# Test-time-training layer on eight cores: heads staggered in the gradient and apply stages, Newton-Schulz in groups of six

## The chip, the cores and the metric

One Trainium2 chip, all 8 cores. Each core runs the same program on its own 4096 tokens (two sequences of 2048) out of 32768, without talking to the others. The metric is the device time of the slowest core in microseconds (us).

## The reference, cut to what matters

Per sequence, after a layer norm, a token matrix `x` is projected to q, k, v for 16 heads of width 128 and to three learning rates per head. Per head three 128x128 weight matrices take one gradient step, each gradient is orthogonalized by five Newton-Schulz steps, and the new weights are applied to q. A feed-forward layer runs beside it on the same input; both are added to `x`.

```python
gate_before_act = w0b @ k_t
hidden_before_mul = w2b @ k_t
hidden = silu(gate_before_act) * hidden_before_mul
dhidden = w1b.swapaxes(1, 2) @ v_t
dgate_before_act = silu_backprop(dhidden * hidden_before_mul, gate_before_act)
dw1 = v_t @ (hidden.swapaxes(1, 2) * lr1)
dw0 = dgate_before_act @ (k * lr0)
dw2 = (dhidden * silu(gate_before_act)) @ (k * lr2)
...
for a, b, c in NS_COEFS:            # zeropower, each of dw0, dw1, dw2
    A = x @ x.swapaxes(1, 2)
    B = b * A + c * (A @ A)
    x = a * x + B @ x
...
w0b = _renorm(w0b + dw0, w0_norm)   # and w1b, w2b
o = (w1b @ (silu(w0b @ q_t) * (w2b @ q_t))).swapaxes(1, 2)
o = o * rsqrt(mean(o * o, axis=-1, keepdims=True) + 1e-05) * o_norm_w
```

## The kernel before

A small scheduler (`Sched`) takes instructions in program order. Each engine runs its own instructions strictly in that order; between engines, and between two instructions of one engine other than TensorE, semaphores enforce the hazards on named buffers. A PSUM bank is one buffer, and so is a whole SBUF slot such as `GH`. DMAs of the "sync" queue are issued by SyncE in program order as well: a store that waits for its data holds up every load written after it.

The program runs in stages, with all data in SBUF or HBM in between. Layer norm, the qkv projection (L448) and the feed-forward's gate and up matmuls (L542) come first; o-projection (L961) and the feed-forward's down matmul (L1007) come last. The change is in the three stages between, which loop over 32 items `hm` (2 sequences x 16 heads), here called heads:

- **Gradient stage, `p4a(hm)`, L609 to L728.** Each head has one of two sets of SBUF slots (`par[hm % 2]`) and three PSUM banks (`pb[3*(hm % 2)+i]`). Four loads on SyncE bring k and v, transposed (`KF`, `VF`) and plain (`KT`, `VT`). A forward loop over 16 token tiles takes two matmuls per tile (L650, L654) into one of two banks, `bank[sc % 2]`; VectorE evicts 256 columns with a scale (L659) and then ScalarE 128 columns (L662). Elementwise work on 128x2048 tiles follows: ScalarE sigmoid (L666), VectorE L668, GpSimd L670, L672, L674, VectorE L676, L678, L681, two tiny products (L684, L687), GpSimd L690 and L693 (k times learning rate, into `KF` and `KT`), VectorE L696. Then 6 x 16 accumulating matmuls (L709, L714) form the three gradients and their transposes, which VectorE (L719) and ScalarE (L722) copy out; VectorE squares and sums each gradient (L725).
- **Newton-Schulz stage, L768 to L807.** 5 steps over 96 matrices, with six PSUM banks and six scratch pairs in turn. Per matrix and step: matmul L776, VectorE scale L779, matmul L782, VectorE L785, four matmuls L788 to L798, ScalarE L802 writes the new X, VectorE L805 the new transposed X. They stand matrix after matrix. Ahead of the loop, 96 pairs of scalings (L756, L760).
- **Apply stage, `p4c(hm)`, L825 to L928.** Four sets of slots (`parc[hm % 4]`). Per head: SyncE loads transposed q (L845) and the old weights (L849); the new weights are normed (VectorE L851 to L870, ScalarE L858) and transposed (TensorE L875, VectorE L878); four 512-column pieces of both hidden matmuls (L882, L886), silu on ScalarE (L890), the product on VectorE (L893); 16 output matmuls (L900), each copied out by VectorE (L904); the square on GpSimd (L908), the sum on VectorE (L910), root and reciprocal (L913, L917), the scaling with it on VectorE (L920), the gain on GpSimd (L923), and the store on SyncE (L926).

The loops are plain:

```python
        for hm in range(P4_HM):
            p4a(hm)
...
        for hm in range(P4_HM):
            p4c(hm)
```

Of the kernel before, what the change touches and what calls it, by code (L numbers as in the profile page):

```python
# [211 lines left out]
def build_nc():  # L212
# [368 lines left out]
    if STAGE >= 4:  # L581
# [27 lines left out]
        def p4a(hm):  # L609
# [95 lines left out]
            nmB = ("KT", "HID", "KF")
            for j in range(3):
                _, A3, _, B3 = ops[j]
                for sc in range(16):
                    S.c("tensor", lambda e, sc=sc, j=j, A3=A3, B3=B3: e.matmul(  # L709
                        pbk[j][:, 0:128], A3[:, sc, :], B3[:, sc, :],  # L710
                        start=(sc == 0), stop=(sc == 15)),
                        reads=[bb[nmA[j]], bb[nmB[j]]], writes=[bank[j]])
                for sc in range(16):
                    S.c("tensor", lambda e, sc=sc, j=j, A3=A3, B3=B3: e.matmul(  # L714
                        pbk[j][:, 128:256], B3[:, sc, :], A3[:, sc, :],
                        start=(sc == 0), stop=(sc == 15)),
                        reads=[bb[nmA[j]], bb[nmB[j]]], writes=[bank[j]])
# [1 line left out]
                S.c("vector", lambda e, j=j, idx=idx: e.tensor_copy(  # L719
                    DWS3[:, idx, :], pbk[j][:, 0:128]),  # L720
                    reads=[], writes=[bank[j], b_dw[idx]])
                S.c("scalar", lambda e, j=j, idx=idx: e.activation(  # L722
                    XTS3[:, idx, :], pbk[j][:, 128:256], AF.Identity),
                    reads=[], writes=[bank[j], b_xt96[idx]])
# [42 lines left out]
        b_nsB = [ar1.buf() for _ in range(6)]  # L767
        for k, (a_k, b_k, c_k) in enumerate(NS_COEFS):  # L768
            cb2 = float(c_k / (b_k * b_k))
            for idx in range(NMAT):  # L770
# [1 line left out]
                bk = b_pb[bkn]
                pk = pb[bkn]
                xap = DWS3[:, idx, :]
                xtap = XTS3[:, idx, :]
                S.c("tensor", lambda e, pk=pk, xtap=xtap: e.matmul(  # L776
                    pk[:, 0:128], xtap, xtap, start=True, stop=True),
                    reads=[b_xt96[idx]], writes=[bk])
                S.c("vector", lambda e, pk=pk, bkn=bkn, b_k=b_k: e.tensor_scalar(  # L779
                    nsb[bkn], pk[:, 0:128], float(b_k), None, ALU.mult),  # L780
                    reads=[], writes=[bk, b_nsb[bkn]])
                S.c("tensor", lambda e, pk=pk, bkn=bkn: e.matmul(  # L782
                    pk[:, 128:256], nsb[bkn], nsb[bkn], start=True, stop=True),
                    reads=[b_nsb[bkn]], writes=[bk])
                S.c("vector", lambda e, pk=pk, bkn=bkn, cb2=cb2: e.scalar_tensor_tensor(  # L785
                    nsB[bkn], pk[:, 128:256], cb2, nsb[bkn], ALU.mult, ALU.add),
                    reads=[b_nsb[bkn]], writes=[bk, b_nsB[bkn]])
                S.c("tensor", lambda e, pk=pk, bkn=bkn, xap=xap: e.matmul(  # L788
                    pk[:, 256:384], nsB[bkn], xap, start=True, stop=False),
                    reads=[b_nsB[bkn], b_dw[idx]], writes=[bk])  # L790
                S.c("tensor", lambda e, pk=pk, k=k, xap=xap: e.matmul(
                    pk[:, 256:384], aI[:, k * 128:(k + 1) * 128], xap,
                    start=False, stop=True),
                    reads=[b_aI, b_dw[idx]], writes=[bk])
                S.c("tensor", lambda e, pk=pk, bkn=bkn, xap=xap: e.matmul(
                    pk[:, 384:512], xap, nsB[bkn], start=True, stop=False),
                    reads=[b_nsB[bkn], b_dw[idx]], writes=[bk])
                S.c("tensor", lambda e, pk=pk, k=k, xap=xap: e.matmul(  # L798
                    pk[:, 384:512], xap, aI[:, k * 128:(k + 1) * 128],
                    start=False, stop=True),  # L800
                    reads=[b_aI, b_dw[idx]], writes=[bk])
                S.c("scalar", lambda e, pk=pk, xap=xap: e.activation(  # L802
                    xap, pk[:, 256:384], AF.Identity),
                    reads=[], writes=[bk, b_dw[idx]])
                S.c("vector", lambda e, pk=pk, xtap=xtap: e.tensor_copy(  # L805
                    xtap, pk[:, 384:512]),
                    reads=[], writes=[bk, b_xt96[idx]])  # L807

        fence_c = tuple(S.cut())
        ar1.cur = ar1_mark  # L810
# [11 lines left out]
                bufs[k] = Buf(fence_c)  # L822
            parc.append((sl, sm, bufs))

        def p4c(hm):  # L825
# [8 lines left out]
            GHS = sl["GHS"]
            SIL = sl["SIL"]
            OS3 = sl["OS"].rearrange("p (a c) -> p a c", a=16)
            OSQ3 = sl["OSQ"].rearrange("p (a c) -> p a c", a=16)
# [36 lines left out]
            for j in range(3):  # L874
# [3 lines left out]
                S.c("vector", lambda e, j=j: e.tensor_copy(  # L878
                    WT3[:, j, :], pbt[:, 0:128]),
                    reads=[], writes=[b_pbt, bb["WT"]])  # L880
            for t in range(4):
                S.c("tensor", lambda e, t=t: e.matmul(  # L882
                    pbk[0][:, 0:512], WT3[:, 0, :], QF[:, t * 512:(t + 1) * 512],
# [10 lines left out]
                    GHS[:, t * 512:(t + 1) * 512], pbk[1][:, 0:512], 1.0,  # L894
                    SIL[:, t * 512:(t + 1) * 512], ALU.bypass, ALU.mult),
                    reads=[bb["SIL"]], writes=[bank[1], bb["GHS"]])
            for sc in range(16):
# [2 lines left out]
                S.c("tensor", lambda e, sc=sc, pk=pk: e.matmul(  # L900
                    pk[:, 0:128], GHS[:, sc * 128:(sc + 1) * 128], WT3[:, 1, :],
                    start=True, stop=True),
                    reads=[bb["GHS"], bb["WT"]], writes=[bk])
                S.c("vector", lambda e, sc=sc, pk=pk: e.tensor_copy(  # L904
                    OS3[:, sc, :], pk[:, 0:128]),
                    reads=[], writes=[bk, bb["OS"]])
# [185 lines left out]
```

How the kernel before makes its waits and increments, by code:

```python
                def body(e, ops_list=ops_list):  # L172
                    hw = {}
                    for op in ops_list:
                        for key in sorted(op["waits"]):
                            v = op["waits"][key]
                            if hw.get(key, 0) >= v:
                                continue
                            e.wait_ge(sem_of[key], v)
                            hw[key] = v
                        inst = op["fn"](e)
                        if op["kind"] == "d":
                            inst.then_inc(sem_of[self._key(op)], 16)
                        elif op["inc"]:
                            inst.then_inc(sem_of[self._key(op)], 1)
```

## Time and profile before

| what | us |
|---|---|
| runs of the kernel before: median of 2 (12082.09 to 12086.37) | 12084.23 |
| the profiled execution, its own time | 11763.48 |
| its span, core 6 (cores 11691.9 to 11761.8) | 11761.8 |
| gradient stage, 4990 to 6676 of the span | 1686 |
| 96 scalings ahead of Newton-Schulz, 6676 to 6708 | 32 |
| Newton-Schulz loop, 6708 to 8042 | 1334 |
| apply stage, 8042 to 9484 | 1442 |
| o-projection and down matmul, 9484 to the end | 2277 |

The stage bounds are the first and last instructions of the stages on core 6; all cores show the same granted TensorE clock, 0.773 of full speed on average. The profiled execution is 320.75 us shorter than the median of the runs. In the profile, a timeline row is one instruction or a run of the same ones: start, duration, engine, line, operation, and in brackets how long the engine sat idle before it and whose result ended that.

### The profile page before, as it was taken

The page shows a single profiled execution, that of the slowest core. Times are in us where ns is not written, and L with a number is a line of the kernel's source. Part 1 is how long each engine was busy: PE and PEld are TensorE (multiplying, and loading weights), DVE is VectorE, ACT ScalarE, POOL GpSimd, SP SyncE. Part 2 cuts the span into 40 slices and gives each one's busy share as a digit, 9 for nine tenths or more (in the row PEclk, how much of TensorE's full clock was granted, in tenths as well). Part 3 has the DMA queues.
Part 4 walks back from the last instruction along what each step waited for, and adds up shares of the span by engine and source line. Part 5 has one row for each costly group of instructions (what it writes and reads, how often), then busy time and mean ns, then how long its engine had stood idle before and what let it go on. Part 6 is the DMA issues. An engine that isn't in the chain of part 4 may idle for free.

```text
span 11761.8 us, 102005 instructions; the slowest of 8 cores (11691.9 to 11761.8 us)
## 1 busy us (share of the span) xinstructions
PE 6712.4 (57%) x32924; PEld 3141.8 (27%) x33443; DVE 2494.9 (21%) x5200; ACT 1184.6 (10%) x2482; POOL 1350.8 (11%) x581
## 2 busy tenths in 40 slices
PE   0099599990995999922222233332222145678889
PEld 0044244440442444411111122211000012233334
DVE  2121111110311111144444322223333310100000
ACT  2211100000111000011111200001111100000000
POOL 0000000000000000043434200001111100000000
PEclk9999799995997999955555555555555577989999
DMA  3433344448343444422122100000111156555555
GB/s 107 117 71 77 89 59 57 58 59 190 69 80 86 57 59 57 56 45 43 36 43 38 20 1 1 1 1 20 26 29 26 30 93 123 112 150 150 150 150 124
DMA packets 1285288, 810.88 MB, mean 69 GB/s; under 512 B 990496, under 2 KB 1146144, under 8 KB 1280416
## 3 DMA queue, kind: packets, MB, share of 16 engines
q0 software_dynamic: 513184, 276.72, 18.0%
q1 hardware_dynamic: 771584, 527.61, 16.6%
q8 instruction: 281, 4.60, 0.2%
q14 instruction: 239, 1.96, 0.1%
HBM read 667.73 MB, written 236.98 MB: 77 GB/s over the span
## 4 chain that ended last, share of the span: by engine, by line
PE 51%; DVE 13%; DMA 11%; issue 8%; POOL 6%; ACT 5%; SPq 4%; DVEq 1%; ACTq 0%; POOLq 0%
PE pb L542 20%; PE pb L448 11%; PE pb L1007 10%; DMA ar<-x_feat 4%; DMA ar<-x_tok 2%; DVE ar L659 2%; POOL ar L690 1%; DVE ar L676 1%; DMA ar<-wd_t 1%; DVE ar L785 1%; DVE ar L779 1%; SPq L430 1%; ACT ar L802 1%; PE pb L782 1%; DMA ar<-w_nat 1%
## 5 line engine op out<-in xcount | busy, mean ns | idle before, releaser
L542 PE MATMUL pb<-ar 128*128 128x512 bf16 x11038 | 2428.3, 380 | 263.0 <-DVE ar L554 246.6
L448 PE MATMUL pb<-ar 128*128 128x512 bf16 (+1 forms) x6533 | 1348.2, 366 | 927.7 <-DMA ar<-xn_h 892.7
L542 PEld LDWEIGHTS pb<-ar 128*128 128x128 bf16 x11264 | 1104.1, 98 | 1586.6 <-issue 263.9
L1007 PE MATMUL pb<-ar 128*128 128x512 bf16 x5519 | 1218.7, 381 | 209.7 <-DMA ar<-hdn_h 203.5
L448 PEld LDWEIGHTS pb<-ar 128*128 128x128 bf16 x6656 | 619.5, 99 | 1656.9 <-issue 939.2
L1007 PEld LDWEIGHTS pb<-ar 128*128 128x128 bf16 x5632 | 552.8, 98 | 875.5 <-issue 216.9
L709 PE MATMUL pb<-ar 128*128 128x128 bf16 x1536 | 139.4, 263 | 1010.5 <-POOL ar L693 1010.5
L961 PE MATMUL pb<-ar 128*128 128x512 bf16 x2007 | 509.7, 412 | 355.1 <-DVE ar L970 206.0
L554 DVE SCALAR_TENSOR_TENSOR ar<-pb,up_s_sb,ar 128x512 bf16<-128x512 f32 x352 | 248.0, 746 | 2150.9 <-PE pb L542 2150.9
L875 PE MATMUL pbt<-ident,ar 128*128 128x128 bf16 x96 | 25.4, 265 | 893.1 <-DVE ar L870 857.8
L782 PE MATMUL pb<-ar 128*128 128x128 bf16 x480 | 127.3, 265 | 604.2 <-DVE ar L779 604.2
L550 ACT ACTIVATE ar<-pb,gate_s_sb 128x512 bf16<-128x512 f32 x352 | 222.7, 684 | 2431.4 <-PE pb L542 2431.4
L709 PEld LDWEIGHTS pb<-ar 128*128 128x128 bf16 x1536 | 124.0, 121 | 1021.4 <-issue 1021.4
L908 POOL TENSOR_TENSOR ar<-ar 128x2048 bf16<-128x2048 bf16 x32 | 115.1, 3598 | 2348.8 <-DVE ar L904 2348.8
L961 PEld LDWEIGHTS pb<-ar 128*128 128x128 bf16 x2048 | 206.8, 104 | 657.7 <-issue 471.5
L1018 DVE SCALAR_TENSOR_TENSOR ar<-pb,down_s_sb,ar 128x512 f32<-128x512 f32 x128 | 96.1, 751 | 1314.6 <-PE pb L1007 1314.6
L474 ACT ACTIVATE ar<-pb 128x512 bf16<-128x512 f32 x384 | 229.2, 597 | 1429.9 <-PE pb L448 1420.3
L489 DVE TENSOR_TENSOR ar<-ar 128x512 bf16<-128x512 bf16 x256 | 108.8, 425 | 982.8 <-ACT ar L474 982.8
L527 POOL DMA_DIRECT2D ar<-wg_t x88 | 100.5, 1142 | 1788.7 <-PE pb L542 1788.7
L650 PE MATMUL pb<-w02t_sb,ar 128*128 128x256 bf16 x512 | 172.3, 343 | 228.8 <-DVE ar L659 134.8
L788 PE MATMUL pb<-ar 128*128 128x128 bf16 x480 | 127.7, 266 | 297.1 <-DVE ar L785 297.1
L659 DVE TENSOR_SCALAR ar<-pb,rk_sb 128x256 bf16<-128x256 f32 x512 | 247.5, 483 | 193.9 <-PE pb L654 134.9
(129 smaller groups left out, 5565.9 us busy)
## 6 DMA issues: line engine op xcount, KB each, us to landing
...
qkv_h<-ar SPq DMA_DIRECT2D x384, 128.0 KB, 1.8
...
```

The lines of the kernel that those rows point to most:

```text
L448: e.matmul(pb[bank][:, 0:width], xn3[:, a, tc * 128:(tc + 1) * 128], wq3[wslot][:, a, 0:width], start=(a == 0), stop=(a == 15)),
L474: S.c("scalar", lambda e, bank=bank, es=es: e.activation(ev_st[es], pb[bank][:, 0:512], AF.Silu), reads=[b_pb[bank]], writes=[b_ev[es]])
L542: e.matmul(pb[bank][:, 0:512], wv[:, a, :], xn3[:, a, tq * 1024 + t * 512: tq * 1024 + (t + 1) * 512], start=(a == 0), stop=(a == 15)),
L550: S.c("scalar", lambda e, of=of, es=es, gb=gb: e.activation(gtmp[es], pb[gb][:, 0:512], AF.Silu, scale=gate_s_sb[:, of:of + 1]), reads=[b_ ...
L554: S.c("vector", lambda e, of=of, es=es, ub=ub: e.scalar_tensor_tensor(htmp[es], pb[ub][:, 0:512], up_s_sb[:, of:of + 1], gtmp[es], ALU.mul ...
L650: S.c("tensor", lambda e, sc=sc, pk=pk: e.matmul(pk[:, 0:256], KF3[:, sc, :], w02t_sb3[:, h, :], start=True, stop=True), reads=[bb["KF"], ...
L659: S.c("vector", lambda e, sc=sc, pk=pk, u=u: e.tensor_scalar(GH3[:, sc, :], pk[:, 0:256], rk3[:, u, h:h + 1], None, ALU.mult), reads=[b_rk ...
L709: S.c("tensor", lambda e, sc=sc, j=j, A3=A3, B3=B3: e.matmul(pbk[j][:, 0:128], A3[:, sc, :], B3[:, sc, :], start=(sc == 0), stop=(sc == 15 ...
L782: S.c("tensor", lambda e, pk=pk, bkn=bkn: e.matmul(pk[:, 128:256], nsb[bkn], nsb[bkn], start=True, stop=True), reads=[b_nsb[bkn]], writes= ...
L788: S.c("tensor", lambda e, pk=pk, bkn=bkn, xap=xap: e.matmul(pk[:, 256:384], nsB[bkn], xap, start=True, stop=False), reads=[b_nsB[bkn], b_d ...
L961: S.c("tensor", lambda e, hh=hh, t=t, ws=ws: e.matmul(pb[t][:, 0:512], wo_b3[ws][:, hh, :], of3[:, hh, t * 512:(t + 1) * 512], start=(hh = ...
L1007: S.c("tensor", lambda e, a=a, t=t, ws=ws, bank=bank: e.matmul(pb[bank][:, 0:512], wdb3[ws][:, a, :], hb3[:, a, t * 512:(t + 1) * 512], st ...
```

## The change

The gradient stage is split: `p4a(hm)` keeps loads, forward loop and elementwise work, and `p4a_dw(hm)` takes the 96 gradient matmuls with their copies and sums. The loop writes `p4a(hm)` ahead of `p4a_dw(hm - 1)`. The forward loop goes over three banks. Newton-Schulz is written phase by phase for groups of six matrices. The apply stage is split after the weights' transposes into `p4c_pre(hm)` and `p4c_apply(hm)`, written as `p4c_pre(hm)`, `p4c_apply(hm - 1)`; the output matmuls fill a bank with four tiles, which one 512-column copy evicts; the scaling of L920 goes to GpSimd. No arithmetic is added or left out.

```diff
             for sc in range(16):
-                bk = bank[sc % 2]
-                pk = pbk[sc % 2]
+                bk = bank[sc % 3]
+                pk = pbk[sc % 3]
...
+        def p4a_dw(hm):
+            p = hm % 2
...
         for hm in range(P4_HM):
             p4a(hm)
+            if hm > 0:
+                p4a_dw(hm - 1)
+        p4a_dw(P4_HM - 1)
...
         for k, (a_k, b_k, c_k) in enumerate(NS_COEFS):
             cb2 = float(c_k / (b_k * b_k))
-            for idx in range(NMAT):
-                bkn = idx % 6
...
+            for g0 in range(0, NMAT, 6):
+                grp = list(range(g0, min(g0 + 6, NMAT)))
...
+                for idx in grp:
+                    bk, pk, bkn, xap, xtap = parts(idx)
+                    S.c("tensor", lambda e, pk=pk, xtap=xtap: e.matmul(
+                        pk[:, 0:128], xtap, xtap, start=True, stop=True),
+                        reads=[b_xt96[idx]], writes=[bk])
+                for idx in grp:
+                    bk, pk, bkn, xap, xtap = parts(idx)
+                    S.c("vector", lambda e, pk=pk, bkn=bkn, b_k=b_k: e.tensor_scalar(
+                        nsb[bkn], pk[:, 0:128], float(b_k), None, ALU.mult),
+                        reads=[], writes=[bk, b_nsb[bkn]])
...
-        def p4c(hm):
+        def p4c_pre(hm):
...
+        def p4c_apply(hm):
...
-            for sc in range(16):
-                bk = bank[sc % 2]
-                pk = pbk[sc % 2]
...
-                    OS3[:, sc, :], pk[:, 0:128]),
+            for scg in range(4):
+                bk = bank[scg % 2]
+                pk = pbk[scg % 2]
+                for si in range(4):
+                    sc = scg * 4 + si
...
+                S.c("vector", lambda e, scg=scg, pk=pk: e.tensor_copy(
+                    OS[:, scg * 512:(scg + 1) * 512], pk[:, 0:512]),
                     reads=[], writes=[bk, bb["OS"]])
...
-            S.c("vector", lambda e: e.tensor_mul(
+            S.c("gpsimd", lambda e: e.tensor_mul(
                 OS3, OS3, oss3[:, 2, :][:, :, None].broadcast_to([128, 16, 128])),
...
         for hm in range(P4_HM):
-            p4c(hm)
+            p4c_pre(hm)
+            if hm > 0:
+                p4c_apply(hm - 1)
+        p4c_apply(P4_HM - 1)
```

In the orders that follow, `ar` is the SBUF arena that holds all slots, `pb` a PSUM bank, and `x16` sixteen instructions in a row. Lines of the kernel after are its own: L728 and L734 are the copy and the sum that were L719 and L725.

VectorE at the start of the gradient stage, before, from the first head's elementwise work on:

```order
L687 TENSOR_TENSOR ar<-lr_sb,rk_sb 128x16
L696 TENSOR_TENSOR ar<-ar,lr_sb 128x2048
L719 CAST ar<-pb 128x128
L725 SCALAR_TENSOR_TENSOR ar<-ar 128x128
L719 CAST ar<-pb 128x128
L725 SCALAR_TENSOR_TENSOR ar<-ar 128x128
L719 CAST ar<-pb 128x128
L725 SCALAR_TENSOR_TENSOR ar<-ar 128x128
L659 TENSOR_SCALAR ar<-pb,rk_sb 128x256 x16
L668 TENSOR_TENSOR ar<-ar 128x2048
```

The same place after:

```order
L696 TENSOR_TENSOR ar<-ar,lr_sb 128x2048
L659 TENSOR_SCALAR ar<-pb,rk_sb 128x256 x16
L668 TENSOR_TENSOR ar<-ar 128x2048
L676 TENSOR_TENSOR ar<-ar 128x16x128
L678 SCALAR_TENSOR_TENSOR ar<-ar 128x2048
L681 TENSOR_TENSOR ar<-ar 128x2048
L684 TENSOR_TENSOR ar<-lr_sb,rk_sb 128x16
L687 TENSOR_TENSOR ar<-lr_sb,rk_sb 128x16
L696 TENSOR_TENSOR ar<-ar,lr_sb 128x2048
L728 CAST ar<-pb 128x128
L734 SCALAR_TENSOR_TENSOR ar<-ar 128x128
L728 CAST ar<-pb 128x128
```

The three copies and sums of a head have moved behind the elementwise work of the head after it. They still stand between one head's L696 and the next head's evictions (L659), but they belong to the head before.

VectorE in the Newton-Schulz loop, before (`pb` is the matrix's bank), three matrices:

```order
L779 TENSOR_SCALAR ar<-pb 128x128
L785 SCALAR_TENSOR_TENSOR ar<-pb,ar 128x128
L805 CAST ar<-pb 128x128
L779 TENSOR_SCALAR ar<-pb 128x128
L785 SCALAR_TENSOR_TENSOR ar<-pb,ar 128x128
L805 CAST ar<-pb 128x128
```

After, from the last scaling ahead of the loop on, two groups of six:

```order
L768 TENSOR_SCALAR ar<-ar 128x128 x96
L795 TENSOR_SCALAR ar<-pb 128x128 x6
L806 SCALAR_TENSOR_TENSOR ar<-pb,ar 128x128 x6
L835 CAST ar<-pb 128x128 x6
L795 TENSOR_SCALAR ar<-pb 128x128 x6
L806 SCALAR_TENSOR_TENSOR ar<-pb,ar 128x128 x6
L835 CAST ar<-pb 128x128 x6
```

What stood once per matrix stands six times in a row, each time on another bank.

SyncE's queue at the start of the apply stage, before (q load, weight load, store):

```order
L845 DMA_TRANSPOSE ar<-qkv_h 128x2048
L849 DMA ar<-w_nat 128x3x128
L926 DMA onrm_h<-ar 128x16x128
L845 DMA_TRANSPOSE ar<-qkv_h 128x2048
L849 DMA ar<-w_nat 128x3x128
```

After:

```order
L866 DMA_TRANSPOSE ar<-qkv_h 128x2048
L870 DMA ar<-w_nat 128x3x128
L866 DMA_TRANSPOSE ar<-qkv_h 128x2048
L870 DMA ar<-w_nat 128x3x128
L966 DMA onrm_h<-ar 128x16x128
L866 DMA_TRANSPOSE ar<-qkv_h 128x2048
L870 DMA ar<-w_nat 128x3x128
L966 DMA onrm_h<-ar 128x16x128
```

The loads run one head ahead; from the third head on, each pair of loads still stands behind a store.

## Rows read from the trace of the kernel before

**Rows 1.** Busy time by stage, core 6: stretch, its length, engines, clock, DMA.

```profile
4990.00:6676.00 1686.00, 452.51 (x4097) 304.08 (x4097) 693.62 (x1025) 228.01 (x642) 677.70 (x160) 0.56 0.21 40
6708.00:8042.00 1334.00, 458.59 (x2873) 268.13 (x2873) 373.96 (x1438) 132.68 (x479) 0.00 (x0) 0.50 0.00 1
8042.00:9484.00 1442.00, 294.73 (x848) 85.59 (x864) 494.59 (x1184) 171.98 (x256) 244.58 (x64) 0.50 0.13 28
9484.00:11761.00 2277.00, 1728.38 (x7526) 759.60 (x7680) 184.59 (x256) 0.00 (x0) 170.06 (x96) 0.90 0.58 135
```

**Rows 2.** Timeline, one head of the gradient stage: start, duration, engine, instruction, idle before.

```profile
5783.96 1.07 DVE L659 TENSOR_SCALAR ar<-pb,rk_sb 128x256 bf16<-128x256 f32 x2
...
5797.50 1.90 ACT L666 ACTIVATE ar<-ar 128x2048 bf16<-128x2048 bf16 x1
...
5808.95 4.05 POOL L674 TENSOR_TENSOR ar<-ar 128x2048 bf16<-128x2048 bf16 x1
5809.16 4.91 DVE L676 TENSOR_TENSOR ar<-ar 128x2048 bf16<-128x2048 bf16 x1 [8.36 <-POOL ar L672]
...
5818.10 2.28 DVE L696 TENSOR_TENSOR ar<-ar,lr_sb 128x2048 bf16<-128x2048 bf16 x1
5818.33 5.52 POOL L690 TENSOR_TENSOR ar<-ar 128x2048 bf16<-128x2048 bf16 x1 [5.34 <-DVE ar L687]
5824.00 3.61 POOL L693 TENSOR_TENSOR ar<-ar 128x2048 bf16<-128x2048 bf16 x1
...
5831.74 0.29 DVE L719 CAST ar<-pb 128x128 bf16<-128x128 f32 x1 [11.35 <-PE pb L709]
...
5832.14 0.29 DVE L725 SCALAR_TENSOR_TENSOR ar<-ar 128x128 bf16<-128x128 bf16 x1
...
5836.03 1.07 DVE L659 TENSOR_SCALAR ar<-pb,rk_sb 128x256 bf16<-128x256 f32 x2
```

**Rows 3.** DMA issues of the gradient stage: queue, count, median us to landing.

```profile
ar<-qkv_h SPq DMA_TRANSPOSE x63, 5.9
```

**Rows 4.** Timeline, one matrix of the Newton-Schulz loop.

```profile
7300.03 0.31 PE L798 MATMUL pb<-aI,ar 128*128 128x128 bf16 x1
...
7300.49 0.28 ACT L802 ACTIVATE ar<-pb 128x128 bf16<-128x128 f32 x1 [2.49 <-PE pb L776]
7301.01 0.29 DVE L805 CAST ar<-pb 128x128 bf16<-128x128 f32 x1 [1.40 <-ACT ar L802]
7301.21 0.28 DVE L779 TENSOR_SCALAR ar<-pb 128x128 bf16<-128x128 f32 x1
...
7301.64 0.27 PE L782 MATMUL pb<-ar 128*128 128x128 bf16 x1 [1.19 <-DVE ar L779]
7302.08 0.29 DVE L785 SCALAR_TENSOR_TENSOR ar<-pb,ar 128x128 bf16<-128x128 f32 x1 [0.59 <-PE pb L782]
...
7302.52 0.27 PE L788 MATMUL pb<-ar 128*128 128x128 bf16 x1 [0.61 <-DVE ar L785]
```

**Rows 5.** Timeline, one head of the apply stage, from store to store.

```profile
8705.97 0.40 SPq L926 DMA_DIRECT2D onrm_h<-ar  x1
...
8719.71 0.27 PE L875 MATMUL pbt<-ident,ar 128*128 128x128 bf16 x1 [0.55 <-DVE ar L878]
...
8720.52 0.59 PE L882 MATMUL pb<-ar 128*128 128x512 bf16 x1 [0.55 <-DVE ar L878]
...
8728.11 0.69 DVE L893 SCALAR_TENSOR_TENSOR ar<-pb,ar 128x512 bf16<-128x512 f32 x1 [0.93 <-PE pb L886]
...
8736.42 3.60 POOL L908 TENSOR_TENSOR ar<-ar 128x2048 bf16<-128x2048 bf16 x1 [30.63 <-DVE ar L904]
...
8744.52 2.29 DVE L920 TENSOR_TENSOR ar<-ar 128x2048 bf16<-128x2048 bf16 x1
8746.96 4.04 POOL L923 TENSOR_TENSOR ar<-ar,gam 128x2048 bf16<-128x2048 bf16 x1 [6.94 <-DVE ar L920]
...
8751.18 0.40 SPq L926 DMA_DIRECT2D onrm_h<-ar  x1
```

More of the change, by code:

```diff
@@ L699, in p4a @@
                 reads=[b_lr], writes=[bb["HID"]])
-            ops = ((sl["DGA"], DGA3, sl["KT"], KT3),
-                   (sl["VT"], VT3, sl["HID"], HID3),
-                   (sl["DB2"], DB23, sl["KF"], KF3))
+        def p4a_dw(hm):
+            p = hm % 2
+            sl, sm, bb = par[p]
+            bank = [b_pb[3 * p + i] for i in range(3)]
+            pbk = [pb[3 * p + i] for i in range(3)]
+            KF3 = sl["KF"].rearrange("p (a c) -> p a c", a=16)
+            KT3 = sl["KT"].rearrange("p (a c) -> p a c", a=16)
+            VT3 = sl["VT"].rearrange("p (a c) -> p a c", a=16)
+            HID3 = sl["HID"].rearrange("p (a c) -> p a c", a=16)
+            DGA3 = sl["DGA"].rearrange("p (a c) -> p a c", a=16)
+            DB23 = sl["DB2"].rearrange("p (a c) -> p a c", a=16)
+            ops = ((DGA3, KT3), (VT3, HID3), (DB23, KF3))
             nmA = ("DGA", "VT", "DB2")
@@ L706, in p4a @@
             for j in range(3):
[L707 removed]
+                A3, B3 = ops[j]
                 for sc in range(16):
[L709 to L711 removed]
+                    S.c("tensor", lambda e, sc=sc, j=j, A3=A3, B3=B3, pbk=pbk:
+                        e.matmul(pbk[j][:, 0:128], A3[:, sc, :], B3[:, sc, :],
+                                 start=(sc == 0), stop=(sc == 15)),
                         reads=[bb[nmA[j]], bb[nmB[j]]], writes=[bank[j]])
                 for sc in range(16):
[L714 to L716 removed]
+                    S.c("tensor", lambda e, sc=sc, j=j, A3=A3, B3=B3, pbk=pbk:
+                        e.matmul(pbk[j][:, 128:256], B3[:, sc, :], A3[:, sc, :],
+                                 start=(sc == 0), stop=(sc == 15)),
                         reads=[bb[nmA[j]], bb[nmB[j]]], writes=[bank[j]])
                 idx = hm * 3 + j
[L719 removed]
+                S.c("vector", lambda e, j=j, idx=idx, pbk=pbk: e.tensor_copy(
                     DWS3[:, idx, :], pbk[j][:, 0:128]),
                     reads=[], writes=[bank[j], b_dw[idx]])
[L722 removed]
+                S.c("scalar", lambda e, j=j, idx=idx, pbk=pbk: e.activation(
                     XTS3[:, idx, :], pbk[j][:, 128:256], AF.Identity),
@@ L769, in build_nc @@
             cb2 = float(c_k / (b_k * b_k))
-            for idx in range(NMAT):
-                bkn = idx % 6
[L772 to L807, printed above, removed]
@@ new lines, in build_nc, with parts @@
+            for g0 in range(0, NMAT, 6):
+                grp = list(range(g0, min(g0 + 6, NMAT)))
+                def parts(idx):
+                    bkn = idx % 6
+                    return (b_pb[bkn], pb[bkn], bkn,
+                            DWS3[:, idx, :], XTS3[:, idx, :])
+                for idx in grp:
[8 more added lines that the diff above has]
+                        reads=[], writes=[bk, b_nsb[bkn]])
+                for idx in grp:
+                    bk, pk, bkn, xap, xtap = parts(idx)
+                    S.c("tensor", lambda e, pk=pk, bkn=bkn: e.matmul(
+                        pk[:, 128:256], nsb[bkn], nsb[bkn], start=True, stop=True),
+                        reads=[b_nsb[bkn]], writes=[bk])
+                for idx in grp:
+                    bk, pk, bkn, xap, xtap = parts(idx)
+                    S.c("vector", lambda e, pk=pk, bkn=bkn, cb2=cb2:
+                        e.scalar_tensor_tensor(
+                            nsB[bkn], pk[:, 128:256], cb2, nsb[bkn],
+                            ALU.mult, ALU.add),
+                        reads=[b_nsb[bkn]], writes=[bk, b_nsB[bkn]])
+                for idx in grp:
+                    bk, pk, bkn, xap, xtap = parts(idx)
+                    S.c("tensor", lambda e, pk=pk, bkn=bkn, xap=xap: e.matmul(
+                        pk[:, 256:384], nsB[bkn], xap, start=True, stop=False),
+                        reads=[b_nsB[bkn], b_dw[idx]], writes=[bk])
+                    S.c("tensor", lambda e, pk=pk, k=k, xap=xap: e.matmul(
+                        pk[:, 256:384], aI[:, k * 128:(k + 1) * 128], xap,
+                        start=False, stop=True),
+                        reads=[b_aI, b_dw[idx]], writes=[bk])
+                for idx in grp:
+                    bk, pk, bkn, xap, xtap = parts(idx)
+                    S.c("tensor", lambda e, pk=pk, bkn=bkn, xap=xap: e.matmul(
+                        pk[:, 384:512], xap, nsB[bkn], start=True, stop=False),
+                        reads=[b_nsB[bkn], b_dw[idx]], writes=[bk])
+                    S.c("tensor", lambda e, pk=pk, k=k, xap=xap: e.matmul(
+                        pk[:, 384:512], xap, aI[:, k * 128:(k + 1) * 128],
+                        start=False, stop=True),
+                        reads=[b_aI, b_dw[idx]], writes=[bk])
+                for idx in grp:
+                    bk, pk, bkn, xap, xtap = parts(idx)
+                    S.c("scalar", lambda e, pk=pk, xap=xap: e.activation(
+                        xap, pk[:, 256:384], AF.Identity),
+                        reads=[], writes=[bk, b_dw[idx]])
+                for idx in grp:
+                    bk, pk, bkn, xap, xtap = parts(idx)
+                    S.c("vector", lambda e, pk=pk, xtap=xtap: e.tensor_copy(
+                        xtap, pk[:, 384:512]),
+                        reads=[], writes=[bk, b_xt96[idx]])
@@ L829, in p4c @@
             sl, sm, bb = parc[p]
-            bank = [b_pb[3 * (p % 2) + i] for i in range(2)]
-            pbk = [pb[3 * (p % 2) + i] for i in range(2)]
-            u0 = half * 16
             QF = sl["QF"]
[L834 to L837, printed above, removed]
             WT3 = sl["WT"].rearrange("p (a c) -> p a c", a=3)
@@ L880, in p4c @@
                     reads=[], writes=[b_pbt, bb["WT"]])
+        def p4c_apply(hm):
+            half = hm // H
+            h = hm % H
+            p = hm % 4
+            sl, sm, bb = parc[p]
+            bank = [b_pb[3 * (p % 2) + i] for i in range(2)]
+            pbk = [pb[3 * (p % 2) + i] for i in range(2)]
+            u0 = half * 16
+            QF = sl["QF"]
+            GHS = sl["GHS"]
+            SIL = sl["SIL"]
+            OS = sl["OS"]
+            OS3 = sl["OS"].rearrange("p (a c) -> p a c", a=16)
+            OSQ3 = sl["OSQ"].rearrange("p (a c) -> p a c", a=16)
+            WT3 = sl["WT"].rearrange("p (a c) -> p a c", a=3)
             for t in range(4):
@@ L896, in p4c @@
                     reads=[bb["SIL"]], writes=[bank[1], bb["GHS"]])
-            for sc in range(16):
-                bk = bank[sc % 2]
-                pk = pbk[sc % 2]
[L900 to L904, printed above, removed]
-                    OS3[:, sc, :], pk[:, 0:128]),
+            for scg in range(4):
[3 more added lines that the diff above has]
+                    sc = scg * 4 + si
+                    S.c("tensor", lambda e, sc=sc, si=si, pk=pk: e.matmul(
+                        pk[:, si * 128:(si + 1) * 128],
+                        GHS[:, sc * 128:(sc + 1) * 128], WT3[:, 1, :],
+                        start=True, stop=True),
+                        reads=[bb["GHS"], bb["WT"]], writes=[bk])
+                S.c("vector", lambda e, scg=scg, pk=pk: e.tensor_copy(
+                    OS[:, scg * 512:(scg + 1) * 512], pk[:, 0:512]),
                     reads=[], writes=[bk, bb["OS"]])
```

1 line of the change is left out of this document (removed).

## The prediction

> **What bounds the kernel now.** I read the busy time by stage first [rows 1]. In the three stages that the change touches no engine is near full: in the gradient stage VectorE and GpSimd each work about 690 of 1686 us, in the Newton-Schulz loop PE shows 459 of 1334 us, in the apply stage VectorE 495 of 1442 us. So each is bound by a chain that hands work from engine to engine, and the timelines show which. In the last stage PE is busy for 1728 of 2277 us; the change does not touch it, nor the 4990 us ahead.
>
> The reader is to see three chains. In the gradient stage one head lasts 5783.96 to 5836.03, 52.1 us, from the first eviction to that of the next head [rows 2]: 13.5 us of forward loop, 22.9 us of elementwise work (5797.50 to the end of L696 at 5820.38), then 15.7 us in which VectorE does almost nothing, because GpSimd finishes L690 and L693, PE then does 96 matmuls, and the next forward loop stands behind them on PE. In Newton-Schulz [rows 4] a matrix goes PE, VectorE, PE, VectorE, PE, and the engines wait for each other: 1334 / 480 = 2.78 us per matrix and step. In the apply stage [rows 5] a head is one serial chain from store to store, 45.2 us: SyncE issues the next head's loads only after the store, which waits for GpSimd.
>
> **The change part by part.** The profiled execution took 11763.5 us, 1.7 more than its span; I sum against it.
>
> *Gradient stage.* Three parts of the 52.1 us move.
> (a) Forward loop. 16 tiles in 13.54 us (5783.96 to 5797.50) are 0.85 us per tile; with two banks a bank's round trip is 1.7 us. Three banks would give 0.57, but VectorE needs 0.59 for each eviction when nothing else holds it (two take 1.07 with 0.48 for the last) [rows 2]. So 15 x 0.59 plus about 0.75 for the last tile and the handover, 9.6 us: 3.9 less.
> (b) The elementwise 22.9 us stay. PE now does the earlier head's 96 matmuls beside them, which costs nothing: all their inputs were finished during the forward loop.
> (c) The 15.7 us after L696 shrink. The forward loop of the next head no longer waits for L690, L693 and 96 matmuls, only for its banks, which the earlier head's three copies free. A copy and its sum take 0.40 + 0.37 us (5831.74 to 5832.14, then 0.29 and a read of 0.08), so three pairs would take 2.3 us. But they now fall onto L690 and L693, where VectorE and GpSimd hold each other up: L676 started 0.21 us after GpSimd's L674, took 4.91 us, and ended 1.1 us after L674 did; L690 started while L696 ran and took 5.52 us where L693 took 3.61 [rows 2]. Both pairs are instructions with two SBUF inputs, as the sum is (gradient times gradient). So I let the first sum (ready at 5820.9) wait for L690's end at 5823.85, the second for L693's at about 5827.8, and the third end at about 5829.0: 8.6 us instead of 15.7, 7.1 less.
> The bounds are 2.3 us (no waiting) and 9.2 us (the copies wait too). I take 8.6, since the sum is nearest to L676. That is 41.1 us per head, 11.0 less, over 31 steps 341 us (no waiting: 17.3 less, 536 us).
>
> The Trainium skill ("SBUF — State Buffer", section "Who interferes with whom") says that a VectorE instruction with two SBUF inputs contends with a GpSimd instruction that reads SBUF, that the later one blocks fully, and that VectorE instructions with at most one SBUF input do not contend outside certain modes. The trace agrees for L676 and L690; that the copy and the eviction, which read PSUM, stay free is shown by no row here. By that rule the sum is the 341 us above, and it speaks against this change: it gives back 195 us of what the new order frees.
>
> *Newton-Schulz.* All 18 VectorE instructions of a group now stand in three rows of six. The handovers, start to start [rows 4]: VectorE to PE 0.43 (7301.21 to 7301.64), PE to VectorE 0.44, last matmul to ScalarE 0.46, ScalarE to VectorE 0.52. Two VectorE instructions that do not depend on each other start 0.20 apart (L805, L779); their duration is 0.29; a dependent pair starts 0.40 apart [rows 2]. I take 0.25 a step, midway between the first two, because each now carries more waits. One period: copies of the last group at 0 to 1.25, scales 1.50 to 2.75 (their matmuls follow the copies by 0.43 and are ready), L785's successors 3.00 to 4.25, PE reads the last at 4.68, the first matrix's last matmul about 0.3 later (matmuls run about 0.1 apart), ScalarE 5.44, the first copy 5.96. So 6.0 us per group instead of 16.7; 80 groups are 480 us, 854 less. Bounds: a step of 0.20 gives 5.4 us and 432, 902 less; one of 0.40 gives 8.5 us and 680, 654 less. The 96 scalings ahead stay.
>
> *Apply stage.* The split hides no load: SyncE's queue is store, q load, weight load, store, so loads still wait for a store, the weights' preparation still waits for them, and it stands ahead of the earlier head's apply on VectorE and PE. The 13.7 us from store to the last transpose [rows 5] stay on the chain. What changes per head:
> - the matmuls follow the last transpose directly instead of its copy: 0.6 less (8719.98 to 8720.52), in 31 heads 19;
> - the output copies: from 8728.80 to GpSimd's start at 8736.42, 7.6 us for 16; now four of the width of L893 (0.69) and 0.10 between, 0.9 ahead of the first and 0.15 behind the last, 4.2 us: 3.4 less;
> - L920, 2.29 on VectorE, becomes a GpSimd product. Before shows none of this shape alone but L693 with 3.61 [rows 2]; less one handover, 1.3 more. At most L690's 5.52, 3.2 more. VectorE is idle then, so I take L693.
> 32 x 2.1 is 67 us. The last apply needs no loads and no preparation and starts under the tail of the one before: 22 less. The first stands behind a second preparation: 6 more. Together 102 us (41 at L690's duration).
>
> The sum: 341 + 854 + 102 = 1297 us; 11763.5 - 1297 = 10466 for the profiled execution. The runs shown lie 320.75 us above that execution, and no row says where. I add it whole: 10787 us. In proportion (12084.23 / 11763.48) it would be 10752.
>
> **The rivals.**
> - *VectorE does not wait for GpSimd.* The sums are short and might slip between L690 and L693; but L676's row shows a wait to the end. 195 us less: 10592.
> - *The Newton-Schulz step is 0.40 us.* For it: the instructions carry waits for two or three semaphores. Against it: they are six apart from what they depend on, and L805 to L779 took 0.20. 200 us more: 10987.
> - *Late loads.* The slots of head h+1 are free only when the 96 matmuls of h-1 are done, now only after h's forward loop; before they were loaded a head ahead. The matmuls take at most the 8.4 us between L693's end and the next eviction, then two transposed loads of 5.9 us [rows 3]: 20 us after L666 starts, and the forward loop needs them 24 us or more after it. If each took 11 us, 10 us per head would show, 310 in all: 11097.
> - *The runs carry no extra 321 us.* Then 10466.
> - *Slower: the clock of the last stage.* It was granted 0.90 of the full clock on average over 2277 us, after stages at 0.50 [rows 1]. If PE, busier in Newton-Schulz than before, were then held at the lower of its levels (1.2 of 2.4 GHz), the last stage would take 2277 x 0.90 / 0.50 = 4099, 1822 more: 12609. It decides once about 71% of that stretch (1297 of 1822) runs at the lower level. Against it: the apply stage ahead of it works as thinly as before.
>
> **How the numbers follow.** Forecast 0.52; no waiting for GpSimd 0.18; slow step 0.11; late loads 0.07; no extra 0.10; slower clock 0.02. The predicted time is 10787 us. The range runs from 10450 (no extra, or no waiting with a step of 0.20: 10592 - 48, and a PE clock that rises in Newton-Schulz below that) to 11060 (a step of 0.40 and L690's duration for the new product: 10987 + 61). What lies beyond, late loads, the clock and a sum of all gains without the 321 us, holds about 0.15. A measurement of this kernel can tell about 2% from no change. Faster by over 2%: 0.97; within 2%: 0.01; slower by over 2%: 0.02.
>
> **What would show it right or wrong.** In the timeline of the gradient stage heads follow each other every 41 us; the sums show durations of some 3 us each against 0.29, or 35 us and short sums if I am wrong; evictions start 0.59 apart. In Newton-Schulz six like instructions stand in a row on VectorE, 0.25 apart, and groups follow each other every 6.0 us. In the apply stage stores lie 42 to 43 us apart with the loads straight behind each store; if loads land during the earlier head's apply, I read the queue wrongly, and the stage is far shorter. Late loads would show as PE's forward matmuls waiting for a DMA. The prediction is wrong if the last stage lasts longer than 2277 us, or if a stage saves less than half of its term.

## The result, and the profile after

The changed kernel takes 10753.57 us in the median of 12 runs (10343.33 to 11182.3), the kernel before 12076.45 us (10 runs, 11957.33 to 12641.61); the ratio on record is 0.8535, 95% interval 0.8382 to 0.8688. In most runs of either kernel the cores of one die or both are granted less TensorE clock than the rest and take longer; where no core was, the kernel before took 11727.38 us (measured beside the last experiments) and the changed one 10343.33 and 10347.46, a ratio of 0.882, which lies above that interval because all ten runs of the kernel before are longer than 11950. Against 10343.33 and 10347.46 the predicted 10787 us is 4% too long, and the range, which began at 10450, lies above both. That 10787 is near the median is luck: the median lies 410 us above the shortest run, and the sum had added 320.75 us that are no part of the kernel.

The view of the cores in the profiled execution, span and mean granted clock (1.000 would be the upper level, 2.4 GHz):

```profile
core 1: 10351.8 us, clock 0.821
die 0 (median of its cores): 10346.8 us, clock 0.820
die 1 (median of its cores): 10494.9 us, clock 0.805
```

I read the profile after on core 1, on die 0, and compare with core 1 of before (span 11711.6 us). From the first and last instructions of each stage on that core:

| stage | before, us | after, us | saved | forecast |
|---|---|---|---|---|
| gradient (first L650 to last L714, now L724) | 1681.8 | 1302.0 | 380 | 341 |
| scalings and Newton-Schulz (to the last L805, now L835) | 1367.9 | 463.4 | 904 | 854 |
| apply (to the last store) | 1410.7 | 1304.5 | 106 | 102 |
| from the last store to the end | 2258.6 | 2290.3 | -32 | 0 |

The busy time by stage, core 1 after, answers to [rows 1]:

```profile
4990.00:6296.00 1306.00, 465.75 (x4097) 296.45 (x4097) 872.75 (x1025) 228.45 (x642) 677.99 (x160) 0.58 0.27 52
6328.00:6757.00 429.00, 396.10 (x2844) 255.73 (x2844) 309.23 (x1428) 105.42 (x479) 0.00 (x0) 0.74 0.01 2
6757.00:8062.00 1305.00, 235.59 (x864) 81.41 (x864) 360.74 (x770) 172.22 (x256) 359.99 (x96) 0.50 0.13 30
8062.00:10352.00 2290.00, 1735.35 (x7680) 759.18 (x7680) 184.56 (x256) 0.00 (x0) 170.06 (x96) 0.90 0.58 134
```

In the Newton-Schulz loop VectorE is now busy 309 of 429 us; in the gradient stage its busy time rose from 694 to 873 us with no work added. The timeline of one head of the gradient stage says why, and answers to [rows 2]:

```profile
5699.09 4.05 POOL L674 TENSOR_TENSOR ar<-ar 128x2048 bf16<-128x2048 bf16 x1
5699.30 4.91 DVE L676 TENSOR_TENSOR ar<-ar 128x2048 bf16<-128x2048 bf16 x1 [8.38 <-POOL ar L672]
...
5708.24 2.28 DVE L696 TENSOR_TENSOR ar<-ar,lr_sb 128x2048 bf16<-128x2048 bf16 x1
5708.46 5.52 POOL L690 TENSOR_TENSOR ar<-ar 128x2048 bf16<-128x2048 bf16 x1 [5.33 <-DVE ar L687]
5710.44 0.28 DVE L728 CAST ar<-pb 128x128 bf16<-128x128 f32 x1
5710.83 3.31 DVE L734 SCALAR_TENSOR_TENSOR ar<-ar 128x128 bf16<-128x128 bf16 x1
...
5714.13 3.61 POOL L693 TENSOR_TENSOR ar<-ar 128x2048 bf16<-128x2048 bf16 x1
5714.45 3.43 DVE L734 SCALAR_TENSOR_TENSOR ar<-ar 128x128 bf16<-128x128 bf16 x1
...
5718.20 0.29 DVE L734 SCALAR_TENSOR_TENSOR ar<-ar 128x128 bf16<-128x128 bf16 x1
5718.42 9.37 DVE L659 TENSOR_SCALAR ar<-pb,rk_sb 128x256 bf16<-128x256 f32 x16
...
5739.73 4.91 DVE L676 TENSOR_TENSOR ar<-ar 128x2048 bf16<-128x2048 bf16 x1 [8.37 <-POOL ar L672]
```

The reader is to see two sums of 3.31 and 3.43 us that end when GpSimd's L690 and L693 end, and a third, with GpSimd idle, of 0.29. The sixteen evictions then run 0.59 us apart without a gap, and the head lasts 40.4 us (L676 to L676), against 52.1 in [rows 2].

One group of six in Newton-Schulz, answering to [rows 4]:

```profile
6522.26 1.34 ACT L830 ACTIVATE ar<-pb 128x128 bf16<-128x128 f32 x6 [3.99 <-PE pb L821]
...
6522.78 1.49 DVE L835 CAST ar<-pb 128x128 bf16<-128x128 f32 x6 [1.48 <-PE pb L824]
...
6523.22 1.47 PE L790 MATMUL pb<-ar 128*128 128x128 bf16 x6
6524.19 1.26 DVE L795 TENSOR_SCALAR ar<-pb 128x128 bf16<-128x128 f32 x6
...
6525.37 1.27 DVE L806 SCALAR_TENSOR_TENSOR ar<-pb,ar 128x128 bf16<-128x128 f32 x6
```

Six scales take 1.26 us, the last of them 0.28: they start 0.20 apart, where I took 0.25. The copies start 0.24 apart.

One head of the apply stage, answering to [rows 5]:

```profile
7299.26 0.40 SPq L966 DMA_DIRECT2D onrm_h<-ar  x1
7299.81 3.52 SPq L866 DMA_TRANSPOSE ar<-qkv_h  x1
...
7306.30 0.56 DVE L872 TENSOR_TENSOR ar<-ar 128x384 f32<-128x384 f32 x1 [15.15 <-DMA ar<-w_nat]
...
7319.61 0.69 DVE L930 SCALAR_TENSOR_TENSOR ar<-pb,ar 128x512 bf16<-128x512 f32 x1 [0.93 <-PE pb L923]
...
7321.14 3.08 DVE L944 CAST ar<-pb 128x512 bf16<-128x512 f32 x4 [0.84 <-PE pb L939]
...
7332.51 3.61 POOL L960 TENSOR_TENSOR ar<-ar 128x2048 bf16<-128x2048 bf16 x1 [4.54 <-DVE ar L957]
7336.26 4.04 POOL L963 TENSOR_TENSOR ar<-ar,gam 128x2048 bf16<-128x2048 bf16 x1
7340.48 0.39 SPq L966 DMA_DIRECT2D onrm_h<-ar  x1
```

Store, load, preparation, apply, store: the order of before, with the q load still behind the store and VectorE still waiting 15 us for the weights. Four copies take 3.08 us, the product on GpSimd 3.61.

### The profile page after: what moved, and what is told of

Read it like the earlier page. It is cut to its first block, busy times and chain, and to the rows that moved or that the text cites. A ratio compares the mean times of both kernels' runs of the same rounds, so it can differ in the third digit from the quotient of the medians.

```text
span 10530.7 us, 101522 instructions; the slowest of 8 cores (10335.5 to 10530.7 us)
## 1 busy us (share of the span) xinstructions
PE 6776.8 (64%) x32924; PEld 3162.3 (30%) x33443; DVE 2477.5 (24%) x4784; ACT 1158.0 (11%) x2482; POOL 1467.0 (14%) x613
## 4 chain that ended last, share of the span: by engine, by line
PE 56%; DMA 12%; DVE 12%; issue 6%; SPq 5%; POOL 5%; ACT 4%; DVEq 1%; ACTq 0%; POOLq 0%
PE pb L542 23%; PE pb L1050 13%; PE pb L448 13%; DMA ar<-x_feat 4%; DVE ar L659 2%; DMA ar<-x_tok 2%; PE pb L1004 2%; DVE ar L676 1%; DMA ar<-wd_t 1%; SPq L430 1%; POOL ar L672 1%; POOL ar L963 1%; DMA ar<-qkv_h 1%; POOL ar L948 1%; POOL ar L960 1%
## 5 line engine op out<-in xcount | busy, mean ns | idle before, releaser
L542 PE MATMUL pb<-ar 128*128 128x512 bf16 x11038 | 2427.0, 380 | 264.7 <-DVE ar L554 248.2
L542 PEld LDWEIGHTS pb<-ar 128*128 128x128 bf16 x11264 | 1103.7, 98 | 1587.2 <-issue 263.8
L1050 PE MATMUL pb<-ar 128*128 128x512 bf16 x5519 | 1388.3, 418 | 199.8 <-DMA ar<-hdn_h 191.0
L448 PEld LDWEIGHTS pb<-ar 128*128 128x128 bf16 x6656 | 620.3, 99 | 1657.2 <-issue 939.9
L1050 PEld LDWEIGHTS pb<-ar 128*128 128x128 bf16 x5632 | 593.1, 105 | 994.9 <-issue 769.0
L1004 PE MATMUL pb<-ar 128*128 128x512 bf16 x2007 | 514.7, 414 | 377.5 <-DVE ar L1013 221.6
L650 PE MATMUL pb<-w02t_sb,ar 128*128 128x256 bf16 x512 | 190.1, 372 | 820.2 <-ACT ar L731 629.4
L1004 PEld LDWEIGHTS pb<-ar 128*128 128x128 bf16 x2048 | 208.3, 105 | 683.7 <-issue 500.5
L650 PEld LDWEIGHTS pb<-w02t_sb,ar 128*128 128x128 bf16 x512 | 53.5, 105 | 984.4 <-issue 984.3
L1044 POOL DMA_DIRECT2D ar<-wd_bf_h x64 | 133.5, 2086 | 1456.6 <-PE pb L1050 1392.3
L439 POOL DMA_DIRECT2D ar<-wqkv_t x26 | 29.8, 1146 | 1887.5 <-PE pb L448 1379.1
L1013 DVE SCALAR_TENSOR_TENSOR ar<-pb,ar 128x512 f32<-128x512 f32 x128 | 88.5, 691 | 810.4 <-DMA ar<-x_feat 491.9
## 6 DMA issues: line engine op xcount, KB each, us to landing
ar<-wd_bf_h POOLq DMA_DIRECT2D x64, 1408.0 KB, 12.2
```

Source lines behind the costliest of these rows:

```text
L448: e.matmul(pb[bank][:, 0:width], xn3[:, a, tc * 128:(tc + 1) * 128], wq3[wslot][:, a, 0:width], start=(a == 0), stop=(a == 15)),
L542: e.matmul(pb[bank][:, 0:512], wv[:, a, :], xn3[:, a, tq * 1024 + t * 512: tq * 1024 + (t + 1) * 512], start=(a == 0), stop=(a == 15)),
L650: S.c("tensor", lambda e, sc=sc, pk=pk: e.matmul(pk[:, 0:256], KF3[:, sc, :], w02t_sb3[:, h, :], start=True, stop=True), reads=[bb["KF"], ...
L1004: S.c("tensor", lambda e, hh=hh, t=t, ws=ws: e.matmul(pb[t][:, 0:512], wo_b3[ws][:, hh, :], of3[:, hh, t * 512:(t + 1) * 512], start=(hh = ...
L1044: S.d("gpsimd", lambda e, oc=oc, ws=ws: e.dma_start(wdb3[ws], wdbf3[:, :, oc * 128:(oc + 1) * 128]), reads=[b_wdbf], writes=[b_wdb[ws]])
L1050: S.c("tensor", lambda e, a=a, t=t, ws=ws, bank=bank: e.matmul(pb[bank][:, 0:512], wdb3[ws][:, a, :], hb3[:, a, t * 512:(t + 1) * 512], st ...
```

## The experiments

Each starts from the changed kernel and, except for the last, undoes or moves one thing. Where no window is shown, a stage's length lies between the same instructions as in the table above. The theory was the prediction's own mechanism, the rivals as quoted. Unless a sentence says otherwise, all of the computation stays.

**The stagger alone.** `p4a_dw(hm)` stands behind `p4a(hm)` again, the three banks stay.

```diff
             p4a(hm)
-            if hm > 0:
-                p4a_dw(hm - 1)
-        p4a_dw(P4_HM - 1)
+            p4a_dw(hm)
```

> The changed kernel with the gradient matmuls of a head written straight behind its own elementwise work again; three banks stay. Theory (the stagger takes L690, L693 and the 96 matmuls off the chain, worth 15.7 us less 8.0): a head lasts about 48 us, the gradient stage about 1540 us, and the sums are short (0.3 us). Rival (most of the gain is the third bank): a head lasts under 44 us, the stage under 1420.

VectorE in one head, timeline of core 0:

```profile
5902.62 2.29 DVE L696 TENSOR_TENSOR ar<-ar,lr_sb 128x2048 bf16<-128x2048 bf16 x1
5915.94 0.29 DVE L728 CAST ar<-pb 128x128 bf16<-128x128 f32 x1 [11.03 <-PE pb L719]
5916.34 0.29 DVE L734 SCALAR_TENSOR_TENSOR ar<-ar 128x128 bf16<-128x128 bf16 x1
...
5950.40 2.28 DVE L696 TENSOR_TENSOR ar<-ar,lr_sb 128x2048 bf16<-128x2048 bf16 x1
```

The wait of 11 us for PE is back, the sum is short (GpSimd has finished), and the head lasts 47.8 us; the stage takes about 1549 us on core 1 (4994 to 6543). Theory as forecast, and the rival falls; the stagger alone is worth 247 us.

**The third bank alone.** `bank[sc % 3]` back to `bank[sc % 2]`, the same for `pbk`.

> The changed kernel with the forward loop on two banks again. Theory: evictions 0.85 us apart instead of 0.59, a head of the gradient stage 44.3 us instead of 40.4, the stage about 1427 us. Rival (once the head's end is off the chain, the third bank is worth nothing, because the first tiles run ahead): 40.4 us, 1306.

Two evictions of the forward loop, core 1:

```profile
5700.53 0.48 DVE L659 TENSOR_SCALAR ar<-pb,rk_sb 128x256 bf16<-128x256 f32 x1 [0.16 <-DVE ar L659]
5701.66 0.48 DVE L659 TENSOR_SCALAR ar<-pb,rk_sb 128x256 bf16<-128x256 f32 x1 [0.64 <-PE pb L654]
```

VectorE waits for PE at every second tile; a head lasts 45.0 us (L676 at 5720.01 and 5764.98), 44.5 on average, the stage 1435 us. The bank is worth 133 us, and the rival falls.

**The cause of the long sums.**

```diff
-                    sl["SG"][:, 0:128], DWS3[:, idx, :], 1.0, DWS3[:, idx, :],
+                    sl["SG"][:, 0:128], pbk[j][:, 0:128], 1.0, DWS3[:, idx, :],
...
-                    reads=[b_dw[idx]], writes=[b_cs, bb["SG"]])
+                    reads=[b_dw[idx]], writes=[bank[j], b_cs, bb["SG"]])
```

One factor is the unrounded gradient in PSUM.

> The changed kernel, but the sum of squares of each gradient (L734) reads one factor from PSUM instead of SBUF, so it has one SBUF input. Theory (VectorE and GpSimd hold each other up only where a VectorE instruction has two SBUF inputs): the sums fall from 2.3 us on average to about 0.3, a head of the gradient stage from 40.4 us to about 34.7, the stage from 1306 us to about 1135. Rival (the long sums wait for something else, a semaphore or GpSimd's work as such): sums stay at 2.3 us, the stage at 1306 us. The other stages stay.

The sums by line, core 2 of this kernel:

```profile
L734 DVE SCALAR_TENSOR_TENSOR ar<-pb,ar 128x128 bf16<-128x128 f32 x96 | 28.0, 292 | 52.7 <-ACT ar L731 52.7
```

One head of it, timeline of the same core:

```profile
5914.54 5.53 POOL L690 TENSOR_TENSOR ar<-ar 128x2048 bf16<-128x2048 bf16 x1 [5.33 <-DVE ar L687]
...
5917.34 0.29 DVE L734 SCALAR_TENSOR_TENSOR ar<-pb,ar 128x128 bf16<-128x128 f32 x1 [0.54 <-ACT ar L731]
...
5919.71 0.29 DVE L734 SCALAR_TENSOR_TENSOR ar<-pb,ar 128x128 bf16<-128x128 f32 x1 [0.54 <-ACT ar L731]
...
5919.93 5.23 DVE L659 TENSOR_SCALAR ar<-pb,rk_sb 128x256 bf16<-128x256 f32 x9
5920.20 3.61 POOL L693 TENSOR_TENSOR ar<-ar 128x2048 bf16<-128x2048 bf16 x1
```

The sums take 292 ns each instead of 2280, though all three of a head run while L690 does (5917.34 to 5920.00, L690 from 5914.54 to 5920.07). So the sums had waited for their second SBUF input. The stage is 1157 us (5240.0 to 6397; 1156 to 1159 on all eight cores, with a granted clock of 0.57 in it on core 2 against 0.58 in the changed kernel), 145 less rather than 171: each sum now also touches the bank that ScalarE reads and waits 0.54 us for it, 52.7 us in all (the idle time in the row), which my expectation missed.

**Smaller groups in Newton-Schulz.** `range(0, NMAT, 6)` and `g0 + 6` become 3.

> The changed kernel with Newton-Schulz in groups of three. Theory (the gain comes from covering the handovers, which three matrices cover only in part): about 3.7 us per group of three, 160 groups, 590 us instead of 429. Rival (VectorE's own 18 instructions per six matrices, 0.20 apart, are the limit, or TensorE's clock): 429 us as with six.

The loop's window and two starts on VectorE, core 1:

```profile
6328.00:6927.00 599.00, 387.78 (x2859) 272.50 (x2859) 330.01 (x1433) 112.45 (x477) 0.00 (x0) 0.50 0.01 1
```

```profile
6603.33 0.69 DVE L795 TENSOR_SCALAR ar<-pb 128x128 bf16<-128x128 f32 x3 [0.17 <-issue]
...
6606.33 0.77 DVE L835 CAST ar<-pb 128x128 bf16<-128x128 f32 x3 [1.43 <-PE pb L790]
6607.02 0.68 DVE L795 TENSOR_SCALAR ar<-pb 128x128 bf16<-128x128 f32 x3
```

3.69 us per group of three against 3.7 forecast, 599 us in all. What is left uncovered is 1.43 us ahead of the copies; a group of six waits as long there (1.48 in its rows), but only half as often.

**The apply stage's split undone.** `p4c_pre(hm)`, `p4c_apply(hm)` in turn.

> The changed kernel with each head's preparation written straight ahead of its own apply again. Theory (the split hides no load, only 0.6 us of a handover per head and something at the end of the stage): stores every 41.3 us, the stage at about 1340 us instead of 1304. Rival (the split hides loads): 7 us more per head, the stage above 1500.

On core 1 stores run from 6782.3 to 8083.3, 41.97 us apart, and the stage takes 1342 us. The split as written is worth 37 us, and not by hiding loads.

**The product back on VectorE.** `gpsimd` becomes `vector` for L960.

> The changed kernel with the scaling of the output (L960) back on VectorE. Theory (a serial chain, the product costs 3.61 us on GpSimd and 2.29 on VectorE): stores 1.3 us closer, 39.3 instead of 40.6, the apply stage about 1262 us instead of 1304. Rival (moving it freed VectorE for the next head): stores further apart than 40.6.

Stores on core 1 from 6794.2 to 8011.2, 39.26 us apart; the stage is 1262 us. Moving the product to GpSimd cost 42 us, and the rival falls.

**The loads ahead of the store.**

```diff
+        p4c_load(0)
+        p4c_load(1)
         for hm in range(P4_HM):
             p4c_pre(hm)
             if hm > 0:
+                if hm + 1 < P4_HM:
+                    p4c_load(hm + 1)
                 p4c_apply(hm - 1)
```

> The changed kernel with the apply stage's loads of head h+1 written ahead of the store of head h-1, so that SyncE issues them while that head is still computed. Theory (the loads are late only because they stand behind the store in SyncE's order): VectorE no longer waits for the weight load, stores follow each other every 33 to 34 us instead of 40.6, of which about 7 us are the next head's preparation blocked by the two GpSimd products; the stage falls from 1304 us to about 1080. If there is no such blocking: 26.4 us per head, about 870. Rival (the transfer itself is the limit): 40.6 us and 1304 as before.

Timeline of core 1:

```profile
7206.01 3.60 POOL L955 TENSOR_TENSOR ar<-ar 128x2048 bf16<-128x2048 bf16 x1 [16.86 <-DVE ar L951]
...
7214.15 3.73 POOL L967 TENSOR_TENSOR ar<-ar 128x2048 bf16<-128x2048 bf16 x1 [4.54 <-DVE ar L964]
7214.52 3.50 DVE L869 SCALAR_TENSOR_TENSOR ar<-ar 128x128 bf16<-128x128 f32 x1
...
7218.02 4.04 POOL L970 TENSOR_TENSOR ar<-ar,gam 128x2048 bf16<-128x2048 bf16 x1
7218.14 4.07 DVE L869 SCALAR_TENSOR_TENSOR ar<-ar 128x128 bf16<-128x128 f32 x1
...
7238.71 3.60 POOL L955 TENSOR_TENSOR ar<-ar 128x2048 bf16<-128x2048 bf16 x1 [16.64 <-DVE ar L951]
```

The wait for the weights is gone, a head lasts 32.7 us (32.3 on average), the stage 1050, and the rival falls. And the same blocking stands in a new place: two weight norms of 3.50 and 4.07 us, which last until GpSimd's two products end.

**The three findings together.** Loads ahead, sums from PSUM written ahead of ScalarE's copy, and the next head's preparation between a head's square and its sum:

```diff
         for hm in range(P4_HM):
-            p4c_pre(hm)
-            if hm > 0:
-                p4c_apply(hm - 1)
-        p4c_apply(P4_HM - 1)
+            p4c_apply(hm)
+            if hm + 1 < P4_HM:
+                p4c_pre(hm + 1)
+            if hm + 2 < P4_HM:
+                p4c_load(hm + 2)
+            p4c_tail(hm)
```

> The changed kernel with three moves that the first runs point to: the gradient sums read one factor from PSUM and stand ahead of ScalarE's copy; the apply stage's loads are written ahead of a store; and a head's weight preparation stands between the previous head's square on GpSimd (L948) and its sum on VectorE, so that it no longer meets the two long GpSimd products. Theory (blocking of two-input VectorE instructions by GpSimd, and the store ahead of the loads, are what is left): a head of the gradient stage takes about 34.7 us, the stage 1130; a head of the apply stage about 26 us instead of 32.7 with the loads alone, the stage about 850; together some 620 us less than the changed kernel, near 9730 where no core is held back. Rival (the preparation is blocked by the square just as long, or the shorter heads wait for loads): 32 us per head, the stage at 1050, near 9930.

The three stages on core 1:

```profile
4988.00:6112.00 1124.00, 461.51 (x4096) 293.18 (x4096) 684.08 (x1023) 227.46 (x640) 678.01 (x160) 0.60 0.30 60
6146.00:6576.00 430.00, 396.14 (x2844) 256.34 (x2844) 309.61 (x1428) 104.92 (x476) 0.00 (x0) 0.74 0.01 2
6576.00:7381.00 805.00, 239.88 (x864) 81.31 (x864) 454.64 (x768) 172.00 (x256) 365.72 (x96) 0.50 0.22 49
```

Two rows of the apply stage, same core:

```profile
7020.13 3.78 POOL L955 TENSOR_TENSOR ar<-ar 128x2048 bf16<-128x2048 bf16 x1 [3.33 <-DVE ar L951]
7020.56 3.50 DVE L869 SCALAR_TENSOR_TENSOR ar<-ar 128x128 bf16<-128x128 f32 x1
```

Median 10236.62 us of 9 runs (lowest 9772.95) against 12062.21 for the kernel before in the same session (7 runs, lowest 11727.38): 0.849 by medians, 0.833 by the lowest. Core 1's span is 9601.0 us, 751 less than in the changed kernel. The gradient stage is as forecast, the apply stage below it (24.5 us between stores instead of 26), since the next head's matmuls and silu also start under the tail. The rival is right in part: the first weight norm of a head still waits for the square, 3.50 us instead of 0.29. The two stages give 179 and 499 of the 751 us; 70 more lie in the last stage (2220 us against 2290), which none of the three moves touches, and why was not tried. This version beats both kernels.

## Why the prediction was wrong

Its mechanisms held; one term and two sizes did not.

The step that failed is the last addition. I took 320.75 us, by which the runs then shown lay above the profiled execution, as something that every run of either kernel carries ("I add it whole"). It is no part of the kernel: a run of the kernel before with all cores granted 0.773 to 0.775 took 11727.38 us, below its profiled execution, and in each of the six longer ones beside it (11962.4 to 12694.69 us) some cores were granted only 0.70 to 0.76. I had the clock of the profiled execution alone, 0.773 on all cores, and no such row for the two runs. I gave the case without it 0.10 and ended the range 16 us below its 10466, which left no room for the stages to gain more than I forecast.

In all the change gained 87 us more than 1297 between the shortest runs (11727.38 - 10343.33 = 1384), and 63 more on core 1. By step:
- *Gradient, (a):* sixteen evictions and the handover were to take 9.6 us; the row shows 9.37 for the evictions, 0.59 apart. Right, and the run with two banks bears it out.
- *(b), (c):* the blocking of the sums came as worked out: 7.9 us from L696's end to the first eviction (5710.52 to 5718.42) where I had 8.6. With the sums from PSUM the stage is 145 us shorter, and in the last experiment, where they also stand ahead of ScalarE's copy, 179; I had priced no waiting at 195, and that rival falls. The Trainium skill's rule ("SBUF — State Buffer", "Who interferes with whom") agrees here in both halves: the sums with two SBUF inputs wait to the end of GpSimd's instruction, while the copy, which reads PSUM, takes 0.28 us beside L690 (5710.44), and in the run with sums from PSUM nine evictions start 0.59 us apart beside L693 (5.23 us from 5919.93 on). I took one head of 52.1 us as the length of all; on core 1 heads follow each other on average every 52.4 us before and 40.3 after (L676 to L676), 12.2 less where I took 11.0, which over 31 heads is 377 of the 380 us.
- *Newton-Schulz:* the handovers were right, the step was mis-sized: the scales and L806 start 0.20 us apart and the copies 0.24, not 0.25. My bound for a step of 0.20 (5.4 us, 432) was added up wrongly: by the working that gave 5.96 us, seventeen steps of 0.20 and 1.71 us of handovers are 5.1 us per group, 409 in all. With 0.24 for the copies it gives 5.3 us and 425; the loop took 429. The groups of three confirm the handovers with 599 us against 590. The granted clock, 0.74 in this loop, did not set the pace between 0.67 and 0.74: core 3 of the run with sums from PSUM takes the same 429 us at 0.67. Groups of six at 0.50 were not seen.

```profile
6439.00:6868.00 429.00, 401.12 (x2844) 258.66 (x2844) 308.69 (x1426) 105.41 (x477) 0.00 (x0) 0.67 0.01 2
```

- *Apply:* right in sum and in parts (102 forecast, 106 measured on core 1; the split 37 us, 35 forecast; the product 42 us dearer, 42 forecast). Stores lie 41.2 us apart (7299.26 to 7340.48) rather than 42 to 43, because I started from a head of 45.2 us on core 6; on core 1 it was 44.1 on average. That SyncE's order keeps the loads behind the store is shown by the run that moves them.
- *Late loads, the slow step, the clock of the last stage:* none came. The last stage's 0.90 is the 0.90 of [rows 1].

On core 1 the part from the last store to the end is 32 us longer, and with 2290 us it passes the 2277 that I had named as a sign of being wrong. That sign could not tell: from its last store to its end the kernel before itself takes 2255 to 2295 us on its eight cores, and cores 0 to 3 of the changed kernel 2281 to 2290. What spreads the cores there was not tried and stays open.
